# Decoder layer on eight cores: factors applied to q, early keys summed apart, fills of zeros

## The chip, the cores and the metric

The kernel runs on the 8 cores of one Trainium2 chip. The cores exchange nothing. Time is the device time of the slowest core in microseconds (us).

## The reference, cut to what matters

```python
# self-attention, 8 heads of 16, T = 256
q, k, v = layernorm(x) @ w_qkv                     # split in heads
scores = q @ k.T / 4, causal
scores = scores + head_scales * (q[:3] @ dirs) * (k[:3] @ dirs)     # "geo"
x = x + softmax(scores) @ v @ w_out
# cross attention, one head, 1601 keys of 64
q = layernorm(x) @ Wq + bq ; k = ctx @ Wk + bk ; v = ctx @ Wv + bv
x = x + softmax(q @ k.T) @ v
# feed-forward: 8 experts (two of them weigh per token) and a shared one, 128 -> 512 -> 128
x = x + normalised(shared(x) + mix of experts(x))
```

## The kernel before, in words

Each core owns 128 of the 1024 tokens, and all of its keys and values are computed on it. Everything is float32; a float32 matmul shows in the trace as two passes, each with a load of weights. Each engine has its program written out by hand, in order; nothing but semaphores couples them, so the order of the code is the order of the work. TensorE's program lies in `tensor`, ScalarE's in `scalar`, VectorE's in `vector`. SP's queue loads in this order: `x_in`, `key_in`, `wv_in`, `cross_in`, `cT`, `ctx_in`, `ffn_in`, then weights of experts; ScalarE's queue loads `x_other` and `geo_in`.

TensorE begins with "fills" (`busy`): matmuls of a constant whose result nobody reads. They also stand in later waits.

The front: `x_ext` and `xc_other` are the centred tokens, turned into `xcT` (own tokens, then the other 128). `geo` is the identity plus the geometric factors; `wkg` is the key weight times `geo`. `root` is 1/sqrt(variance) spread over the columns. Then `q` (twice, once for even and once for odd heads) and `k` go to the eight score matmuls, over masks that are put into the banks first (`mask`).

The middle: for each head exp (`probs`), turning (`turned(n)`: two transposes), copying (`probsT`), and the product with `v` (`sum_heads`, L477, weights of 32 columns). In between TensorE forms products of the cross-attention weights (`wout`, `w2`, `b2`). `rden_wide` is one over the softmax sums, turned at L514. Then `oT`, `x2cT`, and the query `qx`, which waits for the turned column of `rstd` (L537, in the trace L405, the line of the helper).

The cross attention: keys are in an early and a rest group. Early probabilities were taken against the early maximum, so that their sum (`early_sum`) is rescaled by `rescaleT`; it is added to the rest in `context_bank` by a matmul with the identity (L594), and the whole is divided by the denominator (`crdenT`) into `context`. `wv` times `context` gives the new token (`x3`), from which the experts start (L608, L619).

Of the kernel before, what the change touches and what calls it, by code (L numbers as in the profile page):

```python
# [14 lines left out]
F32 = mybir.dt.float32  # L15
# [7 lines left out]
P = 128  # L23
C = 128
# [53 lines left out]
KEY_PACK = [("wkT", C), ("wq", C), ("head_mask", 2)]  # L78
# [14 lines left out]
def decoder_half(nc, x_pack, x_rest, key_pack, geo_pack, w_v, cross_pack, ctxT, ctx, ffn_pack, down_b, expert_w, out):  # L93
    with ExitStack() as st:
        def sb(name, shape, dt=F32):
            return st.enter_context(nc.sbuf_tensor(name, shape, dt))

        def sem(name):
            return st.enter_context(nc.semaphore(name))
# [44 lines left out]
        ones = nc.const_aps.tensor(1.0, [P, 1], BF16).to_broadcast([P, P])  # L144
# [5 lines left out]
        xc_other = sb("xc_other", [P, C])  # L150
        geo = sb("geo", [P, C])
        wkg = sb("wkg", [P, C])
# [11 lines left out]
        q, k = sb("q", [P, 2, P]), sb("k", [P, T])  # L164
# [44 lines left out]
        wkg_filled, wkg_ready = sem("wkg_filled"), sem("wkg_ready")  # L209
# [39 lines left out]
        root_bank = bank(4, T, 2 * T)  # L249
# [143 lines left out]
        def _(pe):  # L393
# [3 lines left out]
            def busy(to, n):  # L397

                for _ in range(n):
                    last = mm(to, ones, ones, start=True, stop=True)  # L400
                return last
# [11 lines left out]
            pe.wait_ge(causal_ready, 1)  # L413
            pe.wait_ge(seen_ready, 1)
            mask(0)
            mask(2)
            mask(4)
            mask(6)
            busy(bank(6, 0, P), WARM_ROOT)
# [15 lines left out]
            pe.wait_ge(wkg_ready, 1)  # L435
            mm(bank(7, 0, T), wkg[:], xcT[:], start=True, stop=True).then_inc(k_filled, 1)  # L436
# [63 lines left out]
            mm(w2_bank, cf("wqT"), cf("wkT_twice_bk"), start=True, stop=True)  # L500
            turned(3)
# [4 lines left out]
            turned(5)  # L506
            turned(6)
            turned(7)
            mm(b2_bank[:, 0:1], cf("wkT_twice_bk")[:, 0:P], cf("bq"), start=True, stop=True)
            mm(b2_bank[:, 1:2], centre[:, 1:V], cf("bv"), start=True, stop=True).then_inc(weights_filled, 1)  # L510
            pe.wait_ge(even_ready[1], 1)
            sum_heads(ORDER[2:4])
# [71 lines left out]
            turn_keys(4)  # L584
            pe.wait_ge(cprobsT_ready[1], 1)
            sum_keys(early_sum_bank, range(EARLY, REST_HIGH), group=1, stop=True).then_inc(early_filled, 1)
            pe.wait_ge(cprobsT_ready[2], 1)
            sum_keys(context_bank, range(REST_HIGH, REST_LOW), start=True)
            pe.wait_ge(crden_ready, 1)
            turned_column(crden_bank, crden[:]).then_inc(crden_turned, 1)  # L590
# [58 lines left out]
        def _(act):  # L649
# [16 lines left out]
            act.wait_ge(wkg_filled, 1)  # L666
            copy(wkg[:], bank(7, 0, C)).then_inc(wkg_ready, 1)
# [338 lines left out]
```

## Time and profile before

| | |
|---|---|
| median of 3 runs | 50.84 us (50.75 to 50.9) |
| the profiled execution | 50.84 us, its span on the slowest core (core 3) 49.1 us |
| spans of the eight cores | 47.6 to 49.1 us |
| TensorE busy, its share of the chain that ended last | 42.6 us, 75% |
| VectorE, ScalarE, GpSimd busy | 25.3, 25.2, 7.8 us |

Times in the trace count from the first instruction of the span. Some 1.7 us of the time lie outside the span.

### The profile page before, as it was taken

How to read it: one execution, taken by the hardware profiler on the slowest of the kernel's cores; microseconds unless marked ns; L12 is line 12 of the kernel's file. 1: busy time of each engine (PE TensorE's matmuls, PEld its weight loads, DVE VectorE, ACT ScalarE, POOL GpSimd, SP SyncE). 2: the span in 40 equal slices, each digit the busy share in tenths (PEclk: the TensorE clock that was granted, in tenths of full speed). 3: DMA queues.
4: the chain of work that ended last, by engine and by line, in shares of the span. 5: the costliest groups of instructions: out<-in, count | busy, mean ns of one | idle time of the engine just before them, and what ended most of it. 6: DMA issues, size and time to landing. Idle time of an engine off the chain costs nothing.

```text
span 49.1 us, 1061 instructions; the slowest of 8 cores (47.6 to 49.1 us)
## 1 busy us (share of the span) xinstructions
PE 42.6 (87%) x380; PEld 35.8 (73%) x380; DVE 25.3 (51%) x84; ACT 25.2 (51%) x88; POOL 7.8 (16%) x24
## 2 busy tenths in 40 slices
PE   3999089999999978999999689999999999999400
PEld 4997077568785856658586369999999999999300
DVE  3154317599780214197944220845899652367430
ACT  0660132499984232039849430199999849540000
POOL 2927200000000041122800013093000000000000
PEclk9999999999999999999999999999999999999998
DMA  0593799989999997999995100000000000000001
GB/s 0 106 170 37 202 242 299 340 254 312 301 331 331 324 381 210 294 244 235 358 361 250 53 0 0 7 7 0 0 0 0 0 0 0 13 0 0 0 0 53
DMA packets 2021, 7.01 MB, mean 143 GB/s; under 512 B 352, under 2 KB 1120, under 8 KB 1632
## 3 DMA queue, kind: packets, MB, share of 16 engines
q1 hardware_dynamic: 1728, 6.81, 47.8%
q10 hardware_dynamic: 288, 0.13, 1.2%
q8 instruction: 3, 0.05, 0.4%
q14 instruction: 2, 0.02, 0.1%
HBM read 6.88 MB, written 0.07 MB: 142 GB/s over the span
## 4 chain that ended last, share of the span: by engine, by line
PE 75%; DMA 9%; DVE 6%; issue 2%; ACT 1%; ACTq 1%; DVEq 0%
PE banks L608 17%; PE banks L619 16%; DMA geo_in<-geo_pack 9%; PE banks L470 5%; PE banks L570 4%; PE banks L563 4%; PE banks L543 4%; PE banks L477 3%; PE banks L446 3%; PE banks L405 2%; PE banks L400 2%; PE banks L483 2%; PE banks L436 1%; PE banks L411 1%; PE banks L599 1%
## 5 line engine op out<-in xcount | busy, mean ns | idle before, releaser
L619 PE MATMUL banks<-expert_in,hid 128*128 128x128 f32 x72 | 9.0, 275 | 0.0
L619 PEld LDWEIGHTS banks<-expert_in,hid 128*128 128x128 f32 x72 | 8.5, 192 | 0.0
L744 ACT ACTIVATE hid<-banks,ffn_in 128x128 f32<-128x128 f32 x28 | 7.6, 382 | 1.5 <-PE banks L608 1.5
L608 PE MATMUL banks<-x3T,expert_in 128*128 128x128 f32 x56 | 7.3, 276 | 0.0
L608 PEld LDWEIGHTS banks<-x3T,expert_in 128*128 128x128 f32 x56 | 6.7, 192 | 0.0
L400 PE MATMUL banks<-const-bfloat16-1.0 128*128 128x128 bf16 x57 | 5.9, 263 | 0.8 <-PEq L998 0.8
L400 PEld LDWEIGHTS banks<-const-bfloat16-1.0 128*128 128x128 bf16 x57 | 5.1, 124 | 1.2 <-issue 1.1
L340 POOL TENSOR_TENSOR rstd<-var_eps,minus_half 128x1 f32<-128x1 f32 (+1 forms) x3 | 1.9, 631 | 18.0 <-ACT squares L657 16.9
L918 DVE SCALAR_TENSOR_TENSOR acc<-banks,mix,acc 128x128 f32<-128x128 f32 x8 | 2.8, 351 | 3.2 <-PE banks L619 3.1
L681 ACT ACTIVATE probs<-banks,nmax 128x256 f32<-128x256 f32 x8 | 3.7, 470 | 0.7 <-DVE nmax L803 0.6
L744 ACT ACTIVATE hid<-pre,ffn_in 128x128 f32<-128x128 f32 x8 | 2.5, 389 | 1.0 <-DVE pre L880 1.0
L470 PE MATMUL banks<-ident,probs 128*128 128x128 f32 x16 | 2.7, 285 | 0.0
L914 DVE SCALAR_TENSOR_TENSOR acc<-down_b_in,mix,acc 128x128 f32<-128x128 f32 x7 | 2.5, 352 | 0.2
L702 ACT ACTIVATE cprobs<-banks,step_nmax 128x384 f32<-128x384 f32 x2 | 1.1, 576 | 2.5 <-DVE step_nmax L842 2.5
L570 PE MATMUL banks<-cprobsT,ctx_in 128*64 128x128 f32 x26 | 2.4, 288 | 0.0
L608 PE MATMUL banks<-x3cT,expert_in 128*128 128x128 f32 x16 | 2.2, 281 | 0.2 <-DVE x3cT L871 0.2
L563 PE MATMUL banks<-ident,cprobs 128*128 128x128 f32 x13 | 2.3, 286 | 0.0
L813 DVE COPY probsT<-banks 128x512 f32<-128x512 f32 x3 | 2.1, 688 | 0.5 <-PE banks L470 0.4
L608 PEld LDWEIGHTS banks<-x3cT,expert_in 128*128 128x128 f32 x16 | 1.9, 191 | 0.4 <-DVE x3cT L871 0.4
L470 PEld LDWEIGHTS banks<-ident,probs 128*128 128x128 f32 x16 | 1.7, 140 | 0.7 <-ACT probs L681 0.3
L653 ACT ACT_TABLE_LOAD x1 | 1.3, 1283 | 1.6 <-PEq L998 1.6
L390 POOL TENSOR_TENSOR sig<-inv_e,z 128x8 f32<-128x8 f32 x1 | 1.7, 1652 | 2.1 <-DVE z L886 2.1
(168 smaller groups left out, 70.5 us busy)
## 6 DMA issues: line engine op xcount, KB each, us to landing
expert_in<-expert_w SPq DMA_DIRECT2D x3, 1536.0 KB, 16.0
down_b_in<-down_b SPq DMA_DIRECT2D x1, 576.0 KB, 18.1
cT<-ctxT SPq DMA_DIRECT2D x1, 448.0 KB, 6.6
ctx_in<-ctx SPq DMA_DIRECT2D x1, 416.0 KB, 8.8
cross_in<-cross_pack SPq DMA_DIRECT2D x1, 257.5 KB, 5.3
key_in<-key_pack SPq DMA_DIRECT2D x1, 129.0 KB, 4.4
x_in<-x_pack SPq DMA_DIRECT2D x1, 64.5 KB, 2.1
geo_in<-geo_pack ACTq DMA_DIRECT2D x1, 64.5 KB, 4.6
```

The source lines that it names most:

```text
L400: last = mm(to, ones, ones, start=True, stop=True)
L470: last = tr(to[:, t * P:(t + 1) * P], probs[:, ORDER[n], t * P:(t + 1) * P], ident[:])
L543: return mm(tile_scores(some, to), qx[half, :], tile_keys(some, high), start=True, stop=True)
L563: last = tr(bank(to, (i - a) * P, (i - a + 1) * P), cprobs[:, i * P:(i + 1) * P], ident[:])
L570: last = mm(to[half * KD:(half + 1) * KD, :], ctx_in[:, ORDER_KEYS[i], :], cprobsT[:, i, :], start=start and n < 2, stop=stop and n >= len ...
L608: last = mm(bank(e % 4, i * P, (i + 1) * P), up_in(e, i), x3T[:] if e >= RAW else x3cT[:], start=True, stop=True)
L619: last = mm(to, hid[:, e % 4, i, :], down_in(e, i), start=(i == 0), stop=(e < E and i == IT - 1))
L681: a.activation(probs[:, h, :], score(h), ACT.Exp, bias=nmax[:, n:n + 1], accum_out=den1[:, h:h + 1]).then_inc(probs_ready, 1)
L744: a.activation(hid[:, e % 4, i, :], pre[:, e, i, :] if e < RAW else bank(e % 4, i * P, (i + 1) * P), ACT.Gelu, bias=ff("up_b")[:, e * IT + ...
L813: return d.tensor_copy(probsT[:, one:other + 1:other - one, :], turned_bank[n].rearrange("p (a k) -> p a k", a=2))
L914: link(d.scalar_tensor_tensor(out=acc[:], in0=down_b_in[:, e, :], scalar=mix[:, e:e + 1], in1=so_far, op0=ALU.mult, op1=ALU.add))
L918: last = d.scalar_tensor_tensor(out=acc[:], in0=down_bank[e % 3], scalar=mix[:, e:e + 1], in1=acc[:], op0=ALU.mult, op1=ALU.add)
```

## The change

The geometric factors are multiplied on the query (`q_raw`, then `q` through `geo`) and the key weight is used as it comes; the centred tokens are turned ahead of the masks, and the masks are spread over the front. In the middle the product for `b2` moves ahead of `turned(3)`, the maximum of the last pair of heads ahead of the first copy, and the second `sum_heads` is cut in two. The copy of `wv` moves ahead of that of `qx_raw`. In the cross attention `early_sum` is multiplied by `rescaleT` and by `crdenT` and has its own product with `wv`, and the matmul with the identity is gone; `crdenT` is copied by ScalarE instead of VectorE. Fills multiply zeros instead of ones, and their numbers change.

```diff
-WARM_START = 27
-WARM_ROOT = 2
-WARM_TURN = 2
-WARM_KEYS = 4
+WARM_START = 31
+WARM_KEYS = 3
-WARM_WAIT = 3
+WARM_WAIT = 1
-WARM_CROSS = 6
+WARM_CROSS = 3
-KEY_PACK = [("wkT", C), ("wq", C), ("head_mask", 2)]
+KEY_PACK = [("wk", C), ("wq", C), ("head_mask", 2)]
-        ones = nc.const_aps.tensor(1.0, [P, 1], BF16).to_broadcast([P, P])
+        zeros = nc.const_aps.tensor(0.0, [P, 1], F32).bitcast(BF16)[:, 0:1].to_broadcast([P, P])
...
TensorE
-            busy(bank(6, 0, P), WARM_TURN)
             pe.wait_ge(key_loaded, 16)
-            pe.wait_ge(geo_ready, 1)
-            mm(bank(7, 0, C), kf("wkT"), geo[:], start=True, stop=True).then_inc(wkg_filled, 1)
             pe.wait_ge(own_ready, 1)
-            mm(bank(6, 0, P), kf("wq"), xcT[:, 0:P], start=True, stop=True).then_inc(q_filled, 1)
+            mm(q_raw_bank, kf("wq"), xcT[:, 0:P], start=True, stop=True).then_inc(q_raw_filled, 1)
...
             pe.wait_ge(other_ready, 1)
-            pe.wait_ge(wkg_ready, 1)
-            mm(bank(7, 0, T), wkg[:], xcT[:], start=True, stop=True).then_inc(k_filled, 1)
+            mm(k_bank, kf("wk"), xcT[:], start=True, stop=True).then_inc(k_filled, 1)
+            mask(2)
+            pe.wait_ge(geo_ready, 1)
+            pe.wait_ge(q_raw_ready, 1)
+            mm(q_bank, geo[:], q_raw[:], start=True, stop=True).then_inc(q_filled, 1)
+            mask(4)
+            mask(6)
...
-            pe.wait_ge(early_sum_ready, 1)
-            mm(context_bank, ident[:], early_sum[:], start=False, stop=False)
             pe.wait_ge(cprobsT_ready[4], 1)
             sum_keys(context_bank, range(LAST_LOW, KT), group=1, stop=True).then_inc(context_filled, 1)
+            pe.wait_ge(early_sum_ready, 2)
+            mm(x3_bank, wv[:, 1:V], early_sum[:], start=True, stop=False)
             pe.wait_ge(context_ready, 1)
-            mm(x3_bank, wv[:, 1:V], context[:], start=True, stop=True).then_inc(x3_filled, 1)
+            mm(x3_bank, wv[:, 1:V], context[:], start=False, stop=True).then_inc(x3_filled, 1)
+            mm(x2_bank[:, 0:V], early_sum[:], wv[:], start=False, stop=False)
             mm(x2_bank[:, 0:V], context[:], wv[:], start=False, stop=True).then_inc(x2_filled, 1)
...
ScalarE
+            act.wait_ge(wv_filled, 1)
+            copy(wv[:], wv_bank).then_inc(wv_ready, 1)
             act.wait_ge(qx_filled, 1)
             copy(qx_raw[:], qx_bank).then_inc(raw_ready, 1)
-            act.wait_ge(wv_filled, 1)
-            copy(wv[:], wv_bank).then_inc(wv_ready, 1)
...
+            copy_keys(3)
             act.wait_ge(rescale_turned, 1)
             copy(rescaleT[:], rescale_bank).then_inc(rescaleT_ready, 1)
-            copy_keys(3)
             copy_keys(4)
+            act.wait_ge(crden_turned, 1)
+            copy(crdenT[:], crden_bank).then_inc(crdenT_ready, 1)
...
VectorE
-            scaled_q(0)
             dve.wait_ge(k_filled, 1)
-            d.tensor_tensor(k[:], bank(7, 0, T), root[:], ALU.mult).then_inc(k_ready, 1)
-            scaled_q(1)
+            d.tensor_tensor(k[:], k_bank, root[:], ALU.mult).then_inc(k_ready, 1)
+            dve.wait_ge(q_filled, 1)
+            for j in range(2):
+                scaled_q(j)
...
-            dve.wait_ge(crden_turned, 1)
-            d.tensor_copy(crdenT[:], crden_bank).then_inc(crdenT_ready, 1)
+            dve.wait_ge(early_sum_ready, 1)
             dve.wait_ge(crdenT_ready, 1)
+            d.tensor_tensor(early_sum[:], early_sum[:], crdenT[:], ALU.mult).then_inc(early_sum_ready, 1)
```

TensorE's queue in the front, from the first fills to the first scores, before (lines of the kernel before):

```order
L400 MATMUL banks<-const-bfloat16-1.0 128x128 x27
L411 MATMUL banks<-masks,identb 128x256 x4
L400 MATMUL banks<-const-bfloat16-1.0 128x128 x2
L423 MATMUL banks<-ident,x_ext 128x128
L423 MATMUL banks<-ident,xc_other 128x128
L400 MATMUL banks<-const-bfloat16-1.0 128x128 x2
L427 MATMUL banks<-geo,key_in 128x128
L429 MATMUL banks<-xcT,key_in 128x128
L405 MATMUL banks<-ident,rstd 128x128 x2
L436 MATMUL banks<-xcT,wkg 128x256
L440 MATMUL banks<-wv_in,xcT 128x128 x2
L400 MATMUL banks<-const-bfloat16-1.0 128x128 x4
```

and after the change (lines of the changed kernel):

```order
L397 MATMUL banks<-const-float32-0.0 128x128 x31
L413 MATMUL banks<-ident,x_ext 128x128
L413 MATMUL banks<-ident,xc_other 128x128
L408 MATMUL banks<-masks,identb 128x256
L419 MATMUL banks<-xcT,key_in 128x128
L402 MATMUL banks<-ident,rstd 128x128 x2
L425 MATMUL banks<-xcT,key_in 128x256
L408 MATMUL banks<-masks,identb 128x256
L429 MATMUL banks<-q_raw,geo 128x128
L408 MATMUL banks<-masks,identb 128x256 x2
L435 MATMUL banks<-wv_in,xcT 128x128 x2
L397 MATMUL banks<-const-float32-0.0 128x128 x3
```

The product with `geo` moved from the head of the row, where everything stood behind it, to a place behind the keys; three of the four masks moved behind the wait for `key_in`.

TensorE's queue in the middle, from the products of weights to the sums over the odd heads, before:

```order
L499 MATMUL banks<-centre,cross_in 128x129
L500 MATMUL banks<-cross_in 128x129
L470 MATMUL banks<-ident,probs 128x128 x4
L477 MATMUL banks<-probsT,v 32x128 x4
L470 MATMUL banks<-ident,probs 128x128 x6
L509 MATMUL banks<-cross_in 128x1
L510 MATMUL banks<-cross_in,centre 128x1
L477 MATMUL banks<-probsT,v 32x128 x4
L514 MATMUL banks<-ident,rden_wide 128x128
L477 MATMUL banks<-probsT,v 32x128 x8
```

and after the change (the lines are the changed kernel's):

```order
L494 MATMUL banks<-centre,cross_in 128x129
L495 MATMUL banks<-cross_in 128x129
L496 MATMUL banks<-cross_in 128x1
L497 MATMUL banks<-cross_in,centre 128x1
L465 MATMUL banks<-ident,probs 128x128 x4
L472 MATMUL banks<-probsT,v 32x128 x4
L465 MATMUL banks<-ident,probs 128x128 x2
L472 MATMUL banks<-probsT,v 32x128 x2
L465 MATMUL banks<-ident,probs 128x128 x4
L472 MATMUL banks<-probsT,v 32x128 x2
L510 MATMUL banks<-ident,rden_wide 128x128
L472 MATMUL banks<-probsT,v 32x128 x8
```

Two matmuls and half of a sum moved ahead of the last two heads' transposes.

TensorE's queue in the cross attention, from the first sum over keys to the product with `wv`, before:

```order
L570 MATMUL banks<-cprobsT,ctx_in 64x128 x3
L563 MATMUL banks<-ident,cprobs 128x128 x2
L405 MATMUL banks<-ident,rescale 128x128
L563 MATMUL banks<-ident,cprobs 128x128 x2
L570 MATMUL banks<-cprobsT,ctx_in 64x128 x6
L405 MATMUL banks<-ident,crden 128x128
L570 MATMUL banks<-cprobsT,ctx_in 64x128 x2
L594 MATMUL banks<-early_sum,ident 128x128
L570 MATMUL banks<-cprobsT,ctx_in 64x128 x2
L599 MATMUL banks<-context,wv 128x128
```

and after the change:

```order
L566 MATMUL banks<-cprobsT,ctx_in 64x128 x3
L559 MATMUL banks<-ident,cprobs 128x128 x2
L402 MATMUL banks<-ident,rescale 128x128
L566 MATMUL banks<-cprobsT,ctx_in 64x128 x3
L559 MATMUL banks<-ident,cprobs 128x128 x2
L402 MATMUL banks<-ident,crden 128x128
L566 MATMUL banks<-cprobsT,ctx_in 64x128 x7
L594 MATMUL banks<-early_sum,wv 128x128
L596 MATMUL banks<-context,wv 128x128
```

The sums over the rest of the keys now stand in one row, and the early keys' matmul stands behind them.

## Rows read from the trace of the kernel before

**Rows 1.** Span and mean granted clock of cores.

```profile
core 3: 49.1 us, clock 0.997
core 5: 47.6 us, clock 1.000
```

**Rows 2.** Chain that ended last, core 3: start us, us, what.

```profile
1.16 4.57 DMA geo_in<-geo_pack
...
33.25 0.89 PE banks L619 x8
```

**Rows 3.** Timeline of core 3, front: start us, us, engine, line, operation [idle before].

```profile
0.76 3.04 PE L400 MATMUL banks<-const-bfloat16-1.0 128*128 128x128 bf16 x27 [0.76 <-PEq L998]
...
6.25 0.46 PE L427 MATMUL banks<-geo,key_in 128*128 128x128 f32 x2 [1.23 <-DVE geo L782]
...
7.19 0.38 ACT L653 ACTIVATE root<-banks 128x256 f32<-128x256 f32 x1 [0.17 <-PE banks L405]
...
7.67 0.66 PE L440 MATMUL banks<-wv_in,xcT 128*128 128x128 f32 x4
...
7.97 0.41 DVE L798 TENSOR_TENSOR k<-banks,root 128x256 f32<-128x256 f32 x1
...
8.17 0.39 PE L400 MATMUL banks<-const-bfloat16-1.0 128*128 128x128 bf16 x4
...
8.53 0.71 PE L446 MATMUL banks<-k,q 32*128 32x256 f32 x8
```

**Rows 4.** Transfers, core 3 (issues at 1.15 and 1.16 us): last number, us to landing.

```profile
key_in<-key_pack SPq DMA_DIRECT2D x1, 129.0 KB, 4.4
...
geo_in<-geo_pack ACTq DMA_DIRECT2D x1, 64.5 KB, 4.6
```

**Rows 5.** Timeline of core 0 (two rows), then of core 5 (one row).

```profile
5.84 0.64 PE L429 MATMUL banks<-xcT,key_in 128*128 128x128 f32 x2
...
8.07 0.71 PE L446 MATMUL banks<-k,q 32*128 32x256 f32 x8
...
7.07 0.71 PE L446 MATMUL banks<-k,q 32*128 32x256 f32 x8
```

**Rows 6.** Timeline of core 3, TensorE, middle.

```profile
13.08 1.01 PE L470 MATMUL banks<-ident,probs 128*128 128x128 f32 x6
13.92 0.28 PE L509 MATMUL banks<-cross_in 128*128 128x1 f32 x2
...
14.35 0.63 PE L477 MATMUL banks<-probsT,v 128*32 128x128 f32 x8
...
15.18 0.65 PE L477 MATMUL banks<-probsT,v 128*32 128x128 f32 x16
```

**Rows 7.** Timeline of core 3, ScalarE and PEld, middle.

```profile
13.07 0.42 PEld L470 LDWEIGHTS banks<-ident,probs 128*128 128x128 f32 x4 [0.20 <-issue]
...
13.77 0.73 ACT L653 ACTIVATE probsT<-banks 128x256 f32<-128x256 f32 x2 [0.18 <-PE banks L470]
```

**Rows 8.** Timeline of core 3, the query.

```profile
17.40 0.56 POOL L340 TENSOR_TENSOR rstd<-var_eps,minus_half 128x1 f32<-128x1 f32 x1 [12.22 <-ACT squares L657]
...
18.22 0.28 ACT L653 ACTIVATE wv<-banks 128x129 f32<-128x129 f32 x1
...
18.55 0.32 PE L405 MATMUL banks<-ident,rstd 128*128 128x128 f32 x1 [0.23 <-ACT wv L653]
```

**Rows 9.** Timeline of core 3, sums over keys to the first expert.

```profile
26.72 0.49 PE L594 MATMUL banks<-early_sum,ident 128*128 128x128 f32 x2
...
27.14 0.44 PE L570 MATMUL banks<-cprobsT,ctx_in 128*64 128x128 f32 x4
...
27.69 0.29 DVE L868 TENSOR_TENSOR context<-banks,crdenT 128x128 f32<-128x128 f32 x1 [0.94 <-PE banks L570]
...
29.30 0.54 POOL L340 TENSOR_TENSOR rstd<-var_eps,minus_half 128x1 f32<-128x1 f32 x1 [4.67 <-ACT squares L657]
...
30.19 0.38 PE L405 MATMUL banks<-ident,rstd 128*128 128x128 f32 x2
```

More of the change, by code:

```diff
@@ L151, in decoder_half @@
         geo = sb("geo", [P, C])
-        wkg = sb("wkg", [P, C])
         bn = sb("bn", [P, 2, 6])
@@ L162, in decoder_half @@
         squares, residual = sb("squares", [P, C + 1]), sb("residual", [P, C])
-        q, k = sb("q", [P, 2, P]), sb("k", [P, T])
+        q_raw, q, k = sb("q_raw", [P, P]), sb("q", [P, 2, P]), sb("k", [P, T])
         v = sb("v", [P, 2, PAIRS * 3 * D])
@@ L245, in decoder_half @@
         y_ready, y_stored = sem("y_ready"), sem("y_stored")
-        root_bank = bank(4, T, 2 * T)
+        root_bank, q_raw_bank, q_bank, k_bank = bank(4, T, 2 * T), bank(6, 0, P), bank(6, P, 2 * P), bank(7, 0, T)
         v_heads = v[:].rearrange("p t (g s d) -> p t g s d", s=3, d=D)[:, :, :, 0:3:2, :]
@@ L399, in busy @@
                 for _ in range(n):
-                    last = mm(to, ones, ones, start=True, stop=True)
+                    last = mm(to, zeros, zeros, start=True, stop=True)
                 return last
@@ L411, in mask @@
                 mm(score(h), identb[:], masks[:], start=True, stop=False)
[L413 to L419, printed above, removed]
             pe.wait_ge(ident_ready, 1)
@@ L423, in _ @@
                 tr(bank(4 + t, 0, P), xc, ident[:]).then_inc(xc_turned, 1)
-            busy(bank(6, 0, P), WARM_TURN)
+            pe.wait_ge(causal_ready, 1)
+            pe.wait_ge(seen_ready, 1)
+            mask(0)
             pe.wait_ge(key_loaded, 16)
-            pe.wait_ge(geo_ready, 1)
-            mm(bank(7, 0, C), kf("wkT"), geo[:], start=True, stop=True).then_inc(wkg_filled, 1)
             pe.wait_ge(own_ready, 1)
-            mm(bank(6, 0, P), kf("wq"), xcT[:, 0:P], start=True, stop=True).then_inc(q_filled, 1)
+            mm(q_raw_bank, kf("wq"), xcT[:, 0:P], start=True, stop=True).then_inc(q_raw_filled, 1)
             pe.wait_ge(rstd_ready, 1)
@@ L500, in _ @@
             mm(w2_bank, cf("wqT"), cf("wkT_twice_bk"), start=True, stop=True)
+            mm(b2_bank[:, 0:1], cf("wkT_twice_bk")[:, 0:P], cf("bq"), start=True, stop=True)
+            mm(b2_bank[:, 1:2], centre[:, 1:V], cf("bv"), start=True, stop=True).then_inc(weights_filled, 1)
             turned(3)
@@ L506, in _ @@
             turned(5)
+            pe.wait_ge(even_ready[1], 1)
+            sum_heads(ORDER[2:4], range(1))
             turned(6)
             turned(7)
[L509 to L512, printed above, removed]
+            sum_heads(ORDER[2:4], range(1, 2))
             pe.wait_ge(wide_ready, 1)
@@ L665, in _ @@
             copy(xcT[:, 0:P], bank(4, 0, P)).then_inc(own_ready, 1)
-            act.wait_ge(wkg_filled, 1)
-            copy(wkg[:], bank(7, 0, C)).then_inc(wkg_ready, 1)
+            act.wait_ge(q_raw_filled, 1)
+            copy(q_raw[:], q_raw_bank).then_inc(q_raw_ready, 1)
             act.wait_ge(root_turned, 1)
@@ L779, in _ @@
                             ).then_inc(xc_other_ready, 1)
+            dve.wait_ge(xc_turned, 2)
+            d.tensor_copy(xcT[:, P:T], bank(5, 0, P)).then_inc(other_ready, 1)
             dve.wait_ge(geo_loaded, 16)
@@ L783, in _ @@
                                    op0=ALU.mult, op1=ALU.add).then_inc(geo_ready, 1)
-            dve.wait_ge(xc_turned, 2)
-            d.tensor_copy(xcT[:, P:T], bank(5, 0, P)).then_inc(other_ready, 1)
             d.tensor_copy(x_ext[:, 0:1], mean_var[:, 0, 0:1]).then_inc(x_ext_ready, 1)
             def scaled_q(j):
-                d.scalar_tensor_tensor(out=q[:, j, :], in0=bank(6, 0, P), scalar=kf("head_mask")[:, j:j + 1],
+                d.scalar_tensor_tensor(out=q[:, j, :], in0=q_bank, scalar=kf("head_mask")[:, j:j + 1],
                                        in1=root[:, 0:P], op0=ALU.mult, op1=ALU.mult).then_inc(q_ready, 1)
             dve.wait_ge(key_loaded, 16)
+            dve.wait_ge(root_ready, 1)
+            dve.wait_ge(k_filled, 1)
+            d.tensor_tensor(k[:], k_bank, root[:], ALU.mult).then_inc(k_ready, 1)
             dve.wait_ge(q_filled, 1)
-            dve.wait_ge(root_ready, 1)
-            scaled_q(0)
-            dve.wait_ge(k_filled, 1)
-            d.tensor_tensor(k[:], bank(7, 0, T), root[:], ALU.mult).then_inc(k_ready, 1)
-            scaled_q(1)
+            for j in range(2):
+                scaled_q(j)
             for n in range(2):
@@ L814, in copy_pair @@
                                      turned_bank[n].rearrange("p (a k) -> p a k", a=2))
-            max_pair(1)
-            max_pair(2)
+            for n in range(1, PAIRS):
+                max_pair(n)
             copy_pair(0).then_inc(even_ready[0], 1)
-            max_pair(3)
             copy_pair(1).then_inc(even_ready[1], 1)
```

10 lines of the change are left out of this document (5 added, 5 removed).

## The prediction

> **What bounds the kernel now.** I read the spans of the cores first. They differ by 1.5 us [rows 1], though all cores do the same work. The timelines say where that comes from: the first score matmul starts at 8.53 on core 3, 8.07 on core 0 and 7.07 on core 5 [rows 3, 5]. On cores 3 and 5, span less this start is 40.57 and 40.53. So nothing behind the scores differs from core to core, and a core is as late as its front. The time is that of the worst front plus a stretch that is the same everywhere.
>
> Next the chain of core 3, the slowest. It opens with the landing of `geo_in` [rows 2]; then come `geo`, the product `wkg` at 6.25, its copy, and `k` at 7.97. `k` ends at 8.38, and the scores start 0.15 later [rows 3]. In that stretch TensorE waits for others: it idled 1.23 ahead of L427, and its four fills at 8.17 only bridge the wait for `k`. Behind the scores the chain is mostly TensorE's own queue. A float32 pass of 128 columns costs 0.11 there (8 in 0.89 [rows 2]). There are two places where it waits for a thing that could come sooner: L405 at 18.55 waits for the copy of `wv`, which ends at 18.50, while GpSimd had `rstd` at 17.96 [rows 8]; and `context` at 27.69 waits for the last sum, which stood behind a matmul with the identity [rows 9].
>
> Last the clock. 27 fills take 3.04 at the start and 4 take 0.39 later [rows 3]: 23 more cost 2.65, 0.115 each, against (at most) 0.06 inside the four with the latency of the last taken off. That is the low level (1.2 GHz) and the high one (2.4 GHz). Core 0 is still low at 5.84: two passes take 0.64 there, and 0.38 at the high level [rows 5, 9].
>
> **The change, term by term.** All times are for core 3 of the profiled execution, which took 50.84, as the median did.
>
> *Front.* TensorE starts when `key_in` is there, at 1.15 + 4.4 = 5.55 [rows 4], and not after `geo`. A start behind a wait costs 0.15 (from `k` to the scores [rows 3]), so it starts at 5.70. Then its queue holds, at the high level: two passes of `q_raw`, 0.29 (the second of a pair behind a wait comes 0.07 late, an estimate from L440, whose four passes take 8.17 - 7.67 = 0.50 instead of 0.44); two columns of `root` 0.22; `k_bank`, two passes of 256 columns, 0.44; a mask 0.11 (256 columns of bf16, two fills); `q_bank` 0.22; two masks 0.22; `v` 0.44; three fills 0.17; and a change from full to 32-row weights. The loads of weights show such a change as 0.20 without work [rows 7], of which 0.15 adds to the last fill. The sum is 2.26, so the scores start at 7.96 instead of 8.53: **0.57 less**. VectorE isn't in the way: `k_bank` is done near 6.81, `k` (0.41) by 7.35, `q` (no longer than `k`) by 7.76, and 0.15 more is 7.91. So the front turns from one that waits for a chain of copies into one bounded by TensorE's queue, with little between the two. Bounds: if the masks and `v` overlap better, VectorE decides, at 7.75 (0.78 less); if a wait between the passes adds up, 0.35 less. Core 0, at the low level up to about 6.3, pays double for the passes of `q_raw`, the columns and `k` from 4.9 on and comes to about 7.85, 0.2 earlier than before. It stays ahead of core 3.
>
> *Fills.* They stand in waits. Those of zeros are as many columns and the same type as those of ones, so I price the swap at nothing. Their cover is the wait for `key_in`: 31 fills and the two transposes end near 4.6, one mask more makes it 4.8, and the wait lasts to 5.7. Without the cover each fill costs 0.06 (high) or 0.115 (low).
>
> *Middle.* The second copy of the last two heads' `probsT` ends at 13.77 + 0.73 = 14.50 [rows 7]; the sum over the odd heads starts at 15.18 [rows 6]. So there are 0.68 of slack, filled with `b2`, a sum and the turn of `rden`. Two of these now stand ahead of the last transposes. `b2` takes 14.35 - 13.92 = 0.43 with a change of shape, 0.34 without the part of that which belongs to the sum. Half a sum between transposes costs 0.13 and two changes of shape, 0.42 in all over the row as it was. The wait for the last exp (0.08) is absorbed. So the last transposes come 0.68 later, their copies end between 15.18 and 15.32 (the second copy now queues behind the first), and the sum starts at 15.42: **0.24 more**. Lower bound 0.10 (the two extra changes alone, beside better packing), upper 0.35. The earlier maximum of the last pair frees ScalarE's last exps 0.14 earlier, but the transposes that use them are late anyway, so it is worth nothing.
>
> *Query.* The copy of `wv` moves into an idle stretch of ScalarE ahead of 18.0. Then L405 waits for `rstd`, 17.96, and starts at 18.05 to 18.15. One fill instead of three keeps the queue free by then. `qx_raw` is copied just ahead of `wv` today, so it ends near 18.33, about when the turned column is done (18.06 + 0.32). **0.45 less**; bounds 0 (if GpSimd's end is drawn early in the profile) and 0.50.
>
> *Cross attention.* The matmul with the identity took from 26.72 to 27.14 with its two changes of shape [rows 9]. It leaves the row ahead of `context`: **0.42 less**. The new work on `early_sum` is one more VectorE operation of 0.29 and two passes for `x3`. The denominator's column now goes through ScalarE behind two copies of keys. I put `crdenT` at 26.8, the second product on `early_sum` from 26.9 to 27.2, and `context` at 27.25, when the sum of the keys is done too. The two passes fall into the wait for `context`, which is 0.29 and the releases. Two more passes stand ahead of `x2`, 0.22, so `rstd` comes only 0.20 earlier. It ended at 29.84 where L405 used it at 30.19 [rows 9]: of 0.35 slack 0.13 is left. Bounds: 0.2 (ScalarE's copies are late and `context` queues behind the product) and 0.5. Three fills less ahead of the transposes of keys are worth nothing, since those transposes wait for exp.
>
> **Sum:** 0.57 - 0.24 + 0.45 + 0.42 = 1.20 less. 50.84 - 1.20 = **49.65**. With the ends of the bounds: 0.35 - 0.35 + 0 + 0.2 = 0.2 less at worst, 0.78 - 0.10 + 0.50 + 0.50 = 1.68 at best; they won't all fall together. Taken one at a time they give 49.35 to 50.1.
>
> **Rivals.**
>
> *The clock stays low (the other side).* Ahead of the wait for `key_in` TensorE now has four fills more in the first row and four fewer behind, and three masks fewer. The clock came up on every core before, on core 0 after 5.84 [rows 5], and on core 3 in spite of an idle 1.23 [rows 3]. If on a late core it comes up only behind the scores, or if products of zeros don't raise it as products of ones did, the 18 passes or so of the front (near 1.9 us of work) cost double: 49.65 + 1.85 = 51.5. It decides the sign once 1.2 us of passes at the high level's price run at the low level, about 11 passes. For it: the margin can't be read from a kernel in which it never happened. Against it: the wait is no longer than the one before. Chance 0.10. The Trainium skill, page "TensorE: Matmul & The Clock Gate", section on the HAM clock gate, says that the slow clock is the default and that activity releases it; by this rule the thinner queue ahead of the wait speaks against the change, and would give that 51.5 on a core whose wait falls badly. The trace agrees as far as the fills of the start are slow and those of 8.17 are fast.
>
> *The front gives less.* Which core is last is a matter of when `key_in` lands and when the clock rises. If a late core is still low at 5.7, `q_raw` and the columns cost double, 0.3 more, while before they cost it too but partly in the shade of the copies. Then the front gives 0.2 and the middle takes its 0.24: 50.1 to 50.3. For it: core 0 was low at 5.84. Against: it must fall on a core with a late key. Chance 0.15.
>
> *More than that.* The order of the middle costs nothing, and the front is bounded by VectorE: 49.1 to 49.35. Chance 0.08.
>
> *It all vanishes.* ScalarE's copies or GpSimd's `rstd` are late at both later places, and the front gives little: 50.7 to 51.0. Chance 0.04.
>
> **How the numbers follow.** Forecast 0.63, with its own range 49.35 to 50.1. The range 49.3 to 50.3 adds the second rival and leaves out the clock, no change and most of the better case. A difference of 0.3% (0.15 us) is about what a measurement of this kernel can tell from none. Faster 0.86, within it 0.04, slower 0.10.
>
> **What the profile will show.** First scores near 7.96 on a core whose key lands at 5.55, and TensorE without idle between `q_raw` and them. The sum over odd heads some 0.24 later against the first scores. The turned column of `rstd` right behind GpSimd. No identity matmul, and `context` some 0.42 sooner behind the early keys' exps. Wrong would be: fills or passes at 0.2 behind 7 us; a wait of L594 of the changed kernel that ends with `crdenT`; a third engine in the front's chain.

## The result and the profile after

| | before | after |
|---|---|---|
| median of 10 runs, same chip | 50.94 us | 49.81 us |
| ratio, 95% interval | | 0.9776 (0.974 to 0.9811) |
| TensorE, VectorE, ScalarE, GpSimd busy | 42.6, 25.3, 25.2, 7.8 us | 44.7, 25.4, 25.2, 7.8 us |

The changed kernel is 1.13 us faster (the ratio says 0.96 to 1.32); 1.19 less than 50.84 was forecast (49.65). On another chip the same kernel stood at 0.9821 (0.9778 to 0.9864), which is 0.9 us (0.7 to 1.1). The profiled execution took 51.32 us because on cores 2 and 6 TensorE's clock rose late; executions 1 us or more above the rest occur in both kernels (three of the ten in each column), and here and below the ratios leave them out while the medians don't.

The spans of the cores come first here, as they did before [rows 1]. Spans and mean granted clock, after:

```profile
core 2: 49.5 us, clock 1.000
...
core 4: 47.8 us, clock 1.000
...
core 6: 49.4 us, clock 1.000
```

Two cores are at least 1.6 us behind the other six (47.0 to 47.8). The page is drawn for the slowest, core 2. Its busy times and the chain that ended last:

```profile
PE 44.7 (90%) x376; PEld 37.3 (75%) x376; DVE 25.4 (51%) x84; ACT 25.2 (51%) x89; POOL 7.8 (16%) x24
...
PE 81%; DVE 6%; DMA 5%; issue 2%; DVEq 0%
```

The chain no longer opens with `geo_in` and the copy of `wkg` [rows 2]. It is still TensorE, whose busy time has risen while the kernel got faster. That rise is the slow front of this core: on core 4 TensorE is busy for 42.6 us, as before. I read everything else on core 4, whose clock was high by 5 us and whose key landed latest:

```profile
DMA to landing us min/median/max: 4.5/4.5/4.5
```

Timeline of core 4, front: start us, us, engine, line, operation [idle before].

```profile
5.66 0.49 PE L419 MATMUL banks<-xcT,key_in 128*128 128x128 f32 x2 [0.54 <-DMA key_in<-key_pack]
...
6.93 0.42 DVE L796 TENSOR_TENSOR k<-banks,root 128x256 f32<-128x256 f32 x1 [0.66 <-PE banks L425]
...
7.28 0.60 DVE L790 SCALAR_TENSOR_TENSOR q<-banks,key_in,root 128x128 f32<-128x128 f32 x2
...
7.63 0.34 PE L397 MATMUL banks<-const-float32-0.0 128*128 128x128 bf16 x3
...
7.90 0.71 PE L441 MATMUL banks<-k,q 32*128 32x256 f32 x8
```

With the issue at 1.16 the key is there at 5.62. TensorE then works without idle for 2.24 us, from 5.66 to 7.90; 2.26 was forecast for its queue. The scores come 2.28 behind the landing. Before, core 3's key was there at 5.55 and the scores came at 8.53 [rows 3, 4], 3.0 behind it.

Core 1, whose key landed earlier (4.31), stands beside it. TensorE there:

```profile
5.23 0.77 PE L419 MATMUL banks<-xcT,key_in 128*128 128x128 f32 x2
...
7.92 0.50 PE L441 MATMUL banks<-k,q 32*128 32x256 f32 x4
```

It doesn't wait for its key. Turns and a mask at the low level fill the time up to 5.23, the two passes of `q_raw` take 0.77 instead of 0.49, and the scores come 2.69 behind them, no earlier than on core 4.

Behind the scores all cores run alike. The first score matmul is taken as zero; the numbers are starts, for `y` the end, and each holds on every core within 0.02. "Stretch" is the change in the time from the row above:

| us behind the first scores | before | after | stretch |
|---|---|---|---|
| sum over the odd heads | 6.64 | 6.94 | +0.30 |
| `x2cT` | 8.58 | 8.87 | -0.01 |
| turned column of `rstd` | 10.02 | 9.86 | -0.45 |
| scores over keys | 11.21 | 11.02 | -0.03 |
| `context` | 19.17 | 18.54 | -0.44 |
| first expert | 20.45 | 19.82 | 0.00 |
| `y` | 38.56 | 37.93 | 0.00 |

The whole is 0.63 less, and 0.24 - 0.45 - 0.42 = 0.63 less was forecast for the three places. So what the measured gain leaves for the front is 1.13 - 0.63 = 0.50 on this chip and 0.9 - 0.63 = 0.3 on the other, each to 0.2 or so, against 0.57.

The rows of the middle, on core 4 after:

```profile
13.21 0.41 PE L472 MATMUL banks<-probsT,v 128*32 128x128 f32 x4
...
13.56 0.66 PE L465 MATMUL banks<-ident,probs 128*128 128x128 f32 x4
...
14.03 0.66 ACT L651 ACTIVATE probsT<-banks 128x256 f32<-128x256 f32 x2 [1.17 <-PE banks L465]
...
14.14 0.41 PE L472 MATMUL banks<-probsT,v 128*32 128x128 f32 x4
...
14.84 0.64 PE L472 MATMUL banks<-probsT,v 128*32 128x128 f32 x16
```

The two halves of the cut sum stand around the last transposes. ScalarE's second copy ends at 14.03 + 0.66 = 14.69, and the sum over the odd heads starts 0.15 later. Before, the copy was done 0.68 ahead of that sum [rows 6, 7]. The slack is gone and the copy binds, but narrowly. The turn of `rden` starts at 14.49, 0.35 ahead of the sum, and before it was 0.26 (14.92 to 15.18), so TensorE's own queue would have been ready 0.09 sooner.

The query, core 4 after:

```profile
16.99 0.28 ACT L651 ACTIVATE wv<-banks 128x129 f32<-128x129 f32 x1
17.06 0.56 POOL L337 TENSOR_TENSOR rstd<-var_eps,minus_half 128x1 f32<-128x1 f32 x1 [11.55 <-ACT squares L655]
...
17.76 0.29 PE L402 MATMUL banks<-ident,rstd 128*128 128x128 f32 x1
```

`wv` is copied by 17.27, `rstd` ends at 17.62, and the turn starts 0.14 behind it; before it came 0.59 behind `rstd` [rows 8].

The cross attention, core 4 after:

```profile
25.59 0.27 ACT L651 ACTIVATE crdenT<-banks 128x128 f32<-128x128 f32 x1
...
25.97 0.29 DVE L865 TENSOR_TENSOR early_sum<-early_sum,crdenT 128x128 f32<-128x128 f32 x1 [0.66 <-ACT crdenT L651]
...
26.33 0.49 PE L594 MATMUL banks<-early_sum,wv 128*128 128x128 f32 x2
26.44 0.29 DVE L867 TENSOR_TENSOR context<-banks,crdenT 128x128 f32<-128x128 f32 x1 [0.18 <-PE banks L566]
...
28.28 0.54 POOL L337 TENSOR_TENSOR rstd<-var_eps,minus_half 128x1 f32<-128x1 f32 x1 [4.46 <-ACT squares L655]
...
28.94 0.38 PE L402 MATMUL banks<-ident,rstd 128*128 128x128 f32 x2
```

The new product L594 runs at 26.33, while VectorE makes `context`. `rstd` ends at 28.82 and is used at 28.94, so 0.12 of slack is left; 0.13 was forecast.

Last the core that was late. Timeline of core 2 after, TensorE:

```profile
0.77 3.47 PE L397 MATMUL banks<-const-float32-0.0 128*128 128x128 bf16 x31 [0.77 <-PEq L997]
4.70 0.45 PE L413 MATMUL banks<-ident,x_ext 128*128 128x128 f32 x1 [0.47 <-DVE x_ext L777]
...
6.59 1.06 PE L425 MATMUL banks<-xcT,key_in 128*128 128x256 f32 x2
...
8.51 1.04 PE L435 MATMUL banks<-wv_in,xcT 128*128 128x128 f32 x4
...
9.65 0.71 PE L441 MATMUL banks<-k,q 32*128 32x256 f32 x8
```

Its key landed at 3.92, early; its `x_in` landed at 3.36, the latest of all cores. Yet the two passes for `k` take 1.06 instead of 0.60 and the four for `v` 1.04 instead of 0.61: the level was 1.2 GHz up to the fills right ahead of the scores, and these stand at 9.65.

### The profile page after: what moved, and what is told of

Read it like the earlier page. It is cut to its first block, busy times and chain, and to the rows that moved or that the text cites. A ratio compares the mean times of both kernels' runs of the same rounds, so it can differ in the third digit from the quotient of the medians.

```text
span 49.5 us, 1054 instructions; the slowest of 8 cores (47.0 to 49.5 us)
## 1 busy us (share of the span) xinstructions
PE 44.7 (90%) x376; PEld 37.3 (75%) x376; DVE 25.4 (51%) x84; ACT 25.2 (51%) x89; POOL 7.8 (16%) x24
## 4 chain that ended last, share of the span: by engine, by line
PE 81%; DVE 6%; DMA 5%; issue 2%; DVEq 0%
PE banks L606 17%; PE banks L617 16%; DMA x_in<-x_pack 5%; PE banks L465 5%; PE banks L559 5%; PE banks L566 4%; PE banks L472 4%; PE banks L539 4%; PE banks L408 3%; PE banks L441 3%; PE banks L402 2%; PE banks L425 2%; PE banks L478 2%; PE banks L435 2%; PE banks L419 2%
## 5 line engine op out<-in xcount | busy, mean ns | idle before, releaser
L397 PE MATMUL banks<-const-float32-0.0 128*128 128x128 bf16 x51 | 5.5, 275 | 0.8 <-PEq L997 0.8
L397 PEld LDWEIGHTS banks<-const-float32-0.0 128*128 128x128 bf16 x51 | 4.8, 131 | 1.1 <-issue 1.1
L472 PE MATMUL banks<-probsT,v 128*32 128x128 f32 x32 | 2.1, 279 | 0.0
L408 PE MATMUL banks<-masks,identb 128*128 128x256 bf16 x8 | 2.1, 348 | 0.0
```

Source lines behind the costliest of these rows:

```text
L397: last = mm(to, zeros, zeros, start=True, stop=True)
L408: mm(score(h), identb[:], masks[:], start=True, stop=False)
L472: last = mm(heads_bank[rows, :], head_values(t, h), probsT[:, h, t * P:(t + 1) * P], start=(h % 2 == 0 and t == 0), stop=(h % 2 == 1 and t ...
```

## The experiments

All stage times below are behind the first scores, as in the table above. Ratios are against the kernel before on the same chip, with its median there 50.62 to 50.68 us.

| run | median, us | ratio (95%) |
|---|---|---|
| e1, front alone | 50.33 | 0.9912 (0.9878 to 0.9946) |
| e2, fills of ones | 49.72 | 0.9812 (0.9776 to 0.9849) |
| e3, middle of before | 49.46 | 0.9752 (0.9719 to 0.9785) |
| e4, masks ahead of the wait | 49.63 | 0.9794 (0.9763 to 0.9824) |
| e5, after again | 49.77 | 0.9821 (0.9778 to 0.9864) |
| e6, order of before in the middle, no `WARM_KEYS` | 49.36 | 0.9716 (0.9661 to 0.977) |
| e12, e6 and masks ahead of the wait | 49.22 | 0.9704 (0.9671 to 0.9737) |

e7 to e10 were run once each (49.75, 49.61, 50.14 and 50.14 us) and are read by their stages. The diffs are cut; "..." marks what is left out.

**e1, the front alone.** The kernel before with the changed front only: its `key_pack`, its order on the three engines and its numbers of fills, which stay fills of ones.

```diff
-            pe.wait_ge(geo_ready, 1)
-            mm(bank(7, 0, C), kf("wkT"), geo[:], start=True, stop=True).then_inc(wkg_filled, 1)
+            mm(q_raw_bank, kf("wq"), xcT[:, 0:P], start=True, stop=True).then_inc(q_raw_filled, 1)
...
```

> The kernel before with the changed front alone (transposes ahead of the masks, key weight without factors, factors on q, 31 fills of ones and 3 instead of 27, 2, 2 and 4). Theory A (the front is bounded by TensorE's queue from the landing of key_in on): on a core whose key lands late the scores start 2.25 to 2.30 us after the landing (before: 3.0), everything behind the scores takes the 38.55 us of before to the end of y, and the time is 0.5 to 0.6 us less than that of before, ratio 0.988 to 0.990. Rival B (the gain came from the fills of zeros and the clock, the fronts are alike): the ratio is above 0.996.

The ratio says 0.45 less (0.27 to 0.62), where 0.5 to 0.6 was expected. Stages behind the scores are those of before to 0.03 (odd heads 6.67, `y` at 38.57). TensorE on core 7, with a high clock:

```profile
5.04 0.46 PE L419 MATMUL banks<-xcT,key_in 128*128 128x128 f32 x2 [0.24 <-ACT xcT L648]
...
7.25 0.71 PE L441 MATMUL banks<-k,q 32*128 32x256 f32 x8
```

and on core 5, the slowest (span 48.5):

```profile
5.04 0.77 PE L419 MATMUL banks<-xcT,key_in 128*128 128x128 f32 x2
...
8.00 0.71 PE L441 MATMUL banks<-k,q 32*128 32x256 f32 x8
```

Both start at 5.04. One needs 2.21 to the scores, the other 2.96, as its clock rose only at 6.58. The slowest core is not one with a late key: its key had landed at 4.69.

**e2, fills of ones.** The changed kernel with the constant of before.

```diff
-        zeros = nc.const_aps.tensor(0.0, [P, 1], F32).bitcast(BF16)[:, 0:1].to_broadcast([P, P])
+        zeros = nc.const_aps.tensor(1.0, [P, 1], BF16).to_broadcast([P, P])
```

> The changed kernel with fills of ones instead of zeros, in the same numbers. Theory A (what the fills multiply is of no account): same time as the changed kernel, 49.7 to 49.9, ratio to before 0.975 to 0.981, every stage behind the scores to 0.02 us the same. Rival B (zeros spare or cost something: they lift the clock later, or keep it): the ratio differs from that of the changed kernel by more than 0.006, and the clock rises at other times.

0.9812, and 0.9821 for e5 with zeros; each stage is the same as after (6.94, 8.87, 11.02, 18.54, 37.93). What the fills multiply has no effect that these runs show.

**e3, the middle of before.** The changed kernel with TensorE's order and VectorE's order of maxima put back.

```diff
-            mm(b2_bank[:, 0:1], ...
-            mm(b2_bank[:, 1:2], ...
             turned(3)
...
             turned(5)
-            pe.wait_ge(even_ready[1], 1)
-            sum_heads(ORDER[2:4], range(1))
             turned(6)
             turned(7)
-            sum_heads(ORDER[2:4], range(1, 2))
+            mm(b2_bank[:, 0:1], ...
+            mm(b2_bank[:, 1:2], ...
+            pe.wait_ge(even_ready[1], 1)
+            sum_heads(ORDER[2:4])
...
-            for n in range(1, PAIRS):
-                max_pair(n)
+            max_pair(1)
+            max_pair(2)
             copy_pair(0).then_inc(even_ready[0], 1)
+            max_pair(3)
```

> The changed kernel with the middle in the order of before (b2 behind turned(7), the second sum whole, the maximum of the last pair behind the first copy). Theory A (the new order of the middle costs what the profile shows): from the first scores to the sum over the odd heads 6.64 us instead of 6.94, to x2cT 8.58 instead of 8.87, and 0.28 us less in time than the changed kernel: ratio to before 0.971 to 0.973. Rival B (the middle's cost is made by the new front, for instance by the copies of v that now come at another time): the stage stays at 6.85 or more.

Core 2, from the scores to the odd heads:

```profile
7.34 0.71 PE L441 MATMUL banks<-k,q 32*128 32x256 f32 x8
...
14.01 0.54 PE L472 MATMUL banks<-probsT,v 128*32 128x128 f32 x12
```

The odd heads come at 6.67 instead of 6.94, and `y` at 37.67 instead of 37.93. The ratios, 0.9752 and 0.9812 for e2 on the same chip, differ by 0.3 us, with intervals nearly as wide. So the new middle costs 0.26 to 0.27; the remaining 0.03 of the 0.30 come with the new front, as e1, whose middle is that of before, has 6.67 too.

**e4, masks ahead of the wait.** The other three masks go where TensorE waits for the key.

```diff
             mask(0)
+            mask(2)
+            mask(4)
+            mask(6)
             pe.wait_ge(key_loaded, 16)
...
-            mask(2)
...
-            mask(4)
-            mask(6)
```

> The changed kernel with all four masks of the even heads ahead of the wait for key_in, behind the transposes. Theory A (TensorE's queue bounds the front): on a core with a late key the scores start earlier against the landing, by 0.33 us less what VectorE then sets (q ends about 2.1 to 2.2 us after the landing), so 2.05 to 2.2 us instead of 2.28; on cores with an early key and a slow clock nothing to 0.1 is gained, as the masks stand ahead of q_raw at the slow price. Time 0.05 to 0.15 less than the changed kernel, ratio to before 0.975 to 0.977. Rival B (VectorE's chain of k and q bounds it already): the 2.28 stays.

On cores with a high clock (core 1) it is 1.91 from the first pass to the scores instead of 2.21 to 2.24, with three masks now ahead of that pass. From the landing of core 1's key (4.89) it is 2.09, as expected, instead of 2.28. The time gains nothing that can be told: 0.9794 against 0.9812, inside both intervals. The slowest core, core 4, TensorE:

```profile
4.61 1.06 PE L408 MATMUL banks<-masks,identb 128*128 128x256 bf16 x4
5.58 0.80 PE L422 MATMUL banks<-xcT,key_in 128*128 128x128 f32 x2
...
8.10 0.71 PE L441 MATMUL banks<-k,q 32*128 32x256 f32 x8
```

At the low clock four masks fill 0.97 us, so they end with the landing of this late key (5.54) and hide nothing more. The clock of this core rose at 6.66.

**e5, the changed kernel again**, unedited, on the chip of e6 to e8.

> The changed kernel itself, on the chip and beside the runs of the next one. Theory A (its parts add up as its trace says, 0.63 us behind the scores, and 0.45 to 0.6 in the front): ratio to before 0.976 to 0.981. Rival B (fills of zeros lift the clock otherwise than the fills of ones of the second experiment did): the ratio lies more than 0.006 from that experiment's 0.981.

The ratio, 0.9821, is a little above the range expected.

On its slowest core, core 4, the key was there at 4.02. TensorE came to it only at 5.17, behind transposes and a mask at the low level, and the scores started at 7.96. So the last core is again one with an early key and a clock that rose late (6.37).

**e6, the best of the parts.** The changed kernel with TensorE's order of before in the middle (the edit of e3 without its part for VectorE, so the early maximum stays), and no `WARM_KEYS` fills ahead of the scores.

```diff
-            busy(bank(5, 0, P), WARM_KEYS)
...
```

> The changed kernel with TensorE's middle in the order of before (the early maximum of the last pair stays) and without the three fills ahead of the first scores. Theory A (TensorE's queue bounds the front, and the order of its middle costs 0.28): scores 0.12 to 0.17 earlier against the landing of key_in, 2.11 to 2.16 us; from the scores to the sum over the odd heads 6.57 to 6.62 us instead of 6.94; behind it as in the changed kernel; time 0.45 us less than the changed kernel, ratio to before 0.967 to 0.971. Rival B (VectorE decides in the front and in the middle): the front stays at 2.28, the middle at 6.75 or more.

On cores with a high clock it is 2.04 from the first pass to the scores (2.21 in e5), the odd heads come at 6.55, and `y` at 37.55. The ratio is 0.0105 below that of e5, which is 0.5 us; 0.45 was expected.

The odd heads come 0.12 sooner than in e3. The last exp of core 2 in e3 (scores at 7.34), then of core 5 in e6 (scores at 7.05) with its sum over the odd heads:

```profile
11.88 0.47 ACT L678 ACTIVATE probs<-banks,nmax 128x256 f32<-128x256 f32 x1
```

```profile
11.44 0.49 ACT L677 ACTIVATE probs<-banks,nmax 128x256 f32<-128x256 f32 x1
...
13.61 0.64 PE L471 MATMUL banks<-probsT,v 128*32 128x128 f32 x16
```

That exp starts 4.54 behind the scores in e3 and 4.39 in e6. TensorE starts all of its work between the scores and the last head's transposes at the same times in both, to 0.01; these transposes, which need that exp, come 0.06 and 0.11 sooner in e6, and all behind them 0.11 or 0.12. So the 0.12 is the early maximum's, and not that of the fills left out.

**e7 and e8, the middle in its two parts.** e7 puts `b2` back behind `turned(7)` and leaves the sum cut; e8 has the sum whole and leaves `b2` ahead.

```diff
 e7
-            mm(b2_bank[:, 0:1], ...
-            mm(b2_bank[:, 1:2], ...
             turned(3)
...
             turned(7)
+            mm(b2_bank[:, 0:1], ...
+            mm(b2_bank[:, 1:2], ...
             sum_heads(ORDER[2:4], range(1, 2))
 e8
-            pe.wait_ge(even_ready[1], 1)
-            sum_heads(ORDER[2:4], range(1))
             turned(6)
             turned(7)
-            sum_heads(ORDER[2:4], range(1, 2))
+            pe.wait_ge(even_ready[1], 1)
+            sum_heads(ORDER[2:4])
```

> The changed kernel with b2 behind turned(7), the second sum still cut. Theory A (two lanes tie in the middle: ScalarE's copies of the last heads, and TensorE's own queue up to the turn of rden, 0.09 us behind them): from the scores to the sum over the odd heads 6.85 us, as the copies come 0.35 earlier and the queue remains. Rival B (b2's place is the whole loss): 6.64.

> The changed kernel with the second sum whole behind turned(7), b2 still ahead of turned(3). Theory A: the two changes of shape are gone from TensorE's queue (0.2 us), but VectorE's last copy and rden_wide now come too late by themselves, since b2 delays turned(5), so 6.85 us from the scores to the sum over the odd heads. Rival B (the cut is the whole loss): 6.64.

e7, core 3, the scores and the odd heads:

```profile
7.27 0.71 PE L441 MATMUL banks<-k,q 32*128 32x256 f32 x8
...
14.09 0.43 PE L472 MATMUL banks<-probsT,v 128*32 128x128 f32 x8
```

e8, core 3:

```profile
7.17 0.71 PE L441 MATMUL banks<-k,q 32*128 32x256 f32 x8
...
13.72 0.33 PE L509 MATMUL banks<-ident,rden_wide 128*128 128x128 f32 x1 [0.16 <-DVE rden_wide L824]
13.97 0.54 PE L472 MATMUL banks<-probsT,v 128*32 128x128 f32 x12
```

They come at 6.82 and 6.80, where 6.85 was expected of both. The early maximum stands in e6, e7, e8 and the changed kernel alike: 6.55 with neither part, 6.82 with the cut alone, 6.80 with `b2` alone, 6.94 with both. So each part alone costs 0.25 to 0.27, both cost 0.39, and undoing one of the two gives back only 0.12 or 0.14. They don't add up, because another lane is next each time. In e7 it is TensorE's own queue, which has no idle there. In e8 it is the turn of `rden`, which waits for VectorE.

**e9, the copy of `wv` back** behind that of `qx_raw`.

```diff
-            act.wait_ge(wv_filled, 1)
-            copy(wv[:], wv_bank).then_inc(wv_ready, 1)
             act.wait_ge(qx_filled, 1)
             copy(qx_raw[:], qx_bank).then_inc(raw_ready, 1)
+            act.wait_ge(wv_filled, 1)
+            copy(wv[:], wv_bank).then_inc(wv_ready, 1)
```

> The changed kernel with ScalarE's copies in the order of before: qx_raw, then wv. Theory A (the copy of wv was all that L405 waited for): from x2cT to the turned column of rstd 1.44 us again instead of 0.99, and 0.45 more from the first scores to the end. Rival B (one fill instead of three made the difference): 1.0 to 1.1.

Core 0:

```profile
17.28 0.27 ACT L651 ACTIVATE wv<-banks 128x129 f32<-128x129 f32 x1
...
17.61 0.32 PE L402 MATMUL banks<-ident,rstd 128*128 128x128 f32 x1 [0.34 <-ACT wv L651]
```

The wait of before is back [rows 8]: 1.44 from `x2cT` to the turn instead of 0.99, and `y` 0.47 later. One order of two copies on ScalarE is worth 0.45 us.

**e10, the cross attention of before** in the changed kernel: the matmul with the identity merges the sums again, `crdenT` is copied by VectorE, and the product of `early_sum` with `wv` is gone.

```diff
...
+            mm(context_bank, ident[:], early_sum[:], start=False, stop=False)
...
-            mm(x3_bank, wv[:, 1:V], early_sum[:], start=True, stop=False)
...
-            mm(x2_bank[:, 0:V], early_sum[:], wv[:], start=False, stop=False)
...
```

> The changed kernel with the early keys merged into the context bank by the identity matmul again, crdenT copied by VectorE. Theory A: from the first keys' scores to context 7.96 us instead of 7.52, and 0.44 more to the end. Rival B (the shorter row of fills ahead of the keys' transposes gave part of it): 7.85 or less.

Core 3:

```profile
25.10 0.49 PE L590 MATMUL banks<-early_sum,ident 128*128 128x128 f32 x2
25.52 0.44 PE L566 MATMUL banks<-cprobsT,ctx_in 128*64 128x128 f32 x4
...
26.42 0.49 PE L596 MATMUL banks<-context,wv 128*128 128x128 f32 x2 [0.46 <-DVE context L864]
```

The matmul and its two changes of shape take 0.42 again, and TensorE idles 0.46 for `context`. `context` and `y` are both 0.44 later than after.

**e11, TensorE waits for `geo` first.** It tests whether the order of the queue alone gave the front its gain, or leaving out the wait for `geo`.

```diff
             pe.wait_ge(key_loaded, 16)
+            pe.wait_ge(geo_ready, 1)
             pe.wait_ge(own_ready, 1)
```

> The changed kernel with TensorE waiting for geo ahead of q_raw, as the kernel before did ahead of wkg. Theory A (the front's gain is this wait on a late core): where geo_in lands behind 5 us, the first pass of key_in starts 0.5 us after the landing of geo_in, 0.6 to 0.7 later than it would, and the scores 2.24 after that pass, as in the changed kernel: the shape of the queue did not get shorter, it starts sooner. Rival B (the front is shorter by its order): the scores come less than 2.1 after that pass.

The profiled execution took 51.18; the other took 56.46, and I draw no ratio from two. On cores with a late `geo_in` (cores 6 and 0, landing at 5.16 and 5.13) TensorE started at 5.64 and 5.60 and the scores came at 7.85 and 7.82. Core 6, TensorE:

```profile
5.64 0.46 PE L420 MATMUL banks<-xcT,key_in 128*128 128x128 f32 x2 [0.65 <-DVE geo L785]
...
7.85 0.50 PE L442 MATMUL banks<-k,q 32*128 32x256 f32 x4
```

That is 2.21 behind the first pass, where it was 2.28 before (6.25 to 8.53 [rows 3]): behind the first pass the queue has hardly become shorter, as expected. From the landing of `geo_in` to the scores it is 2.69 on both cores, against 2.80 on core 3 before (5.73 to 8.53). So the new order with the old wait gives a late core 0.11. The kernel after the change takes 2.28 from the landing of the key where it took 3.0 before, 0.7 less; some 0.6 of that is the wait for `geo` that no longer stands at the head of the queue.

Core 3 of e11 was the surprise; TensorE:

```profile
5.52 0.76 PE L420 MATMUL banks<-xcT,key_in 128*128 128x128 f32 x2 [0.48 <-DVE geo L785]
...
9.48 0.50 PE L442 MATMUL banks<-k,q 32*128 32x256 f32 x4
```

After 0.48 of idle it stayed at the low level until 9.14, as cores 2 and 6 did in the profile after (there the idle stood ahead of the transposes).

**e12, e6 with e4's masks**, the two edits together.

> The sixth experiment (TensorE's middle as before, no fills ahead of the first scores) with the masks of the even heads ahead of the wait for key_in. Theory A: from the first pass of key_in to the scores 1.88 to 1.95 us on a core whose clock is high (VectorE's k, q and the release now bound it, as in the fourth experiment's 1.91), but on a core whose clock rises behind 6 us nothing is gained, as three masks stand ahead at the slow price, and such a core sets the time: ratio to before 0.966 to 0.972, as the sixth. Rival B (late keys set the time): 0.1 us less than the sixth, 0.964 to 0.968.

Core 1, with a high clock:

```profile
5.15 0.39 PE L422 MATMUL banks<-xcT,key_in 128*128 128x128 f32 x2
...
7.06 0.71 PE L440 MATMUL banks<-k,q 32*128 32x256 f32 x8
```

The front takes 1.91, the same as e4, which still had its fills: TensorE now idles 0.12 ahead of the scores for VectorE's `q`, and fewer fills give no more. The slowest core's scores stand at 7.80 (clock risen at 6.39). At 0.9704 this is the fastest of all, 3.0% below the kernel before, though its interval covers e6.

## Why the prediction held, and the step that did not

The time of 49.81 lies in the range (49.3 to 50.3) and the sign is right. By its steps:

- **Front, 0.57 forecast, 0.3 to 0.5 measured: the mis-sized term.** Its mechanism was right: TensorE's queue takes 2.24 from the first pass where 2.26 was worked out, the scores of the core with the late key come at 7.90 where 7.96 was, and e1 shows a gain from this part alone (0.27 to 0.62, so the time of e1 by itself does not exclude 0.57). For a late key the term was even too small: the scores come 0.7 sooner behind the landing. The start behind the wait for the key, put at 0.15, took 0.04. What failed is the sentence that a core at the low clock "stays ahead of core 3". Core 1 after had its key at 4.31 and its clock rose at 6.2; its scores stand at 7.92, level with core 4's. In e1, e2, e3, e5 to e10 and e12 the slowest core is of that kind (7.71 to 8.07): it came to its key with no wait, at the low level. Such a core gains less, since its passes cost double and were partly hidden before. The truth lies between the forecast and the rival "the front gives less", which gave the front 0.2; and it took no late key for it.
- **What the front is measured from.** The worst front after was forecast well (7.96). What differs between chips is the worst front before. In the executions that the ratios of e2 and e5 count, the slowest core's span averages 48.8 us before, where the forecast had 49.1, and 47.8 or 47.9 after. Less the stretch behind the scores (40.5 and 39.9) that puts the last scores at 8.3 before, not at 8.53, and at 7.9 to 8.0 after. The kernel before is slower on the chip of the forecast (50.94 us against 50.6 to 50.7), which fits the 0.50 there.
- **VectorE "little between the two": wrong.** It was put 0.05 ahead of TensorE. `q` of the first pair is done at 7.62 and the scores wait for TensorE until 7.90. e4 and e12 put VectorE's floor at 1.91 behind the first pass, 0.30 under the 2.21 that the queue takes on cores with an early key.
- **Middle, +0.24 forecast, +0.30 measured**, of which 0.03 come with the front. ScalarE's second copy binds as said, with TensorE's queue 0.09 behind it. The earlier maximum, put at nothing, is worth 0.12 with the transposes where they were before (e6 against e3). Whether the new order hides it in full, as the forecast argued, no run shows. With the maximum early on both sides, the new order of TensorE costs 0.39.
- **Query, -0.45 forecast, -0.45 measured.** e9 gives 0.47 back.
- **Cross attention, -0.42 forecast, -0.44 measured.** e10 gives 0.44 back. The sign set as wrong, a wait of L594 that ends with `crdenT`, showed in a harmless form: `early_sum` waited for `crdenT`, and L594 started right behind the sums. VectorE was making `context` meanwhile, so it cost nothing.
- **Fills of zeros, nothing forecast, nothing measured** (e2 against e5).
- **The clock, the rival of the other side.** It was priced at 51.5 us, and in the profiled execution it happened at 51.32: passes at 0.21 stand behind 7 us, its sign, and the scores of core 2 stand 1.75 behind those of core 4, where 1.85 was worked out. It did not take a late key, and it does not set the median. The row shows what stood ahead of it, an idle 0.47 while the fills had run out and `x_in` was late (3.36 against 2.8 to 3.0 on the cores with little or no idle). The Trainium skill, page "TensorE: Matmul & The Clock Gate", section on the HAM clock gate, calls the slow clock the default, which activity releases; the trace agrees, as the cores without that idle rose at 6.2 or earlier. The idle is not enough, though: core 3 of e5 idled 0.48 at the same place and rose at 5.7. What else it takes stays open, and so does whether the change makes it likelier.
- **The bounds.** One slip stands in the sum: the best front by itself (0.78 instead of 0.57) gives 49.44, not 49.35. Nothing rests on it.

## What to carry to other kernels

Where all cores do the same work, take the spans apart into a front and a constant rest. Then ask of a faster front which core will be last next: here the gain on the core with the late transfer was 0.6 us, and a core with a low clock took its place at 7.9 to 8.1. Read the worst core from several executions and chips, as it was 0.2 us earlier on two chips than in the one execution that the forecast used. A copy that another engine waits for is worth looking at before any arithmetic: the order of two copies gave 0.45 us, while putting work ahead of transposes whose copies had 0.68 of slack lost 0.26 against the order of before and 0.39 against the best one. A measured slack is that of one lane. Another lane may stand close behind it, so that two moves cost less than their sum and undoing one of them gives back little.

## What the runs showed of the hardware

- The time at which the clock rises is no property of the kernel. In the profile after it rose at 4.7 on core 4, at 6.1 to 6.2 on cores 0, 1 and 3, and at 9.4 and 9.2 on cores 2 and 6. All three cores on which it came after 9 us (with core 3 of e11) had idled 0.42 to 0.48 in the front with the clock still low. That is not enough to bring it about: core 3 of e5 idled 0.48 where cores 2 and 6 had, and its scores came at 7.83.
- `key_in`, 129 KB, took from 2.6 us (core 7) to 4.5 us (core 4) to land in the same execution.
- A change between full and narrow tiles has a price on TensorE that no added matmul explains: cutting one sum in two, with the same passes in it, moved the sum over the odd heads by 0.14 (the changed kernel against e8) and by 0.27 where TensorE's queue alone decided (e7 against e6), and the loads of weights stand 0.20 without work at such a place [rows 7].
